# Attention and gated feed-forward block: batch 1 is projected ahead of the score steps, and the table of dense work is redrawn

**Trace summary.** The page is one execution under the profiler, slowest core; times in us unless marked ns, Lnnn a source line. Parts: engine busy times, 40 slices in busy tenths (PEclk is TensorE's granted clock), DMA queues, the critical chain, the costliest instruction groups (busy, mean ns, idle before and its releaser), DMA issues.

```text
span 256.2 us, 5298 instructions
## 1 busy us (share of the span) xinstructions
PE 220.3 (86%) x2058; PEld 167.0 (65%) x2058; DVE 170.6 (67%) x349; ACT 122.1 (48%) x239; POOL 126.4 (49%) x188
## 2 busy tenths in 40 slices
PE   6998499799799997969899899977998798978950
PEld 6998499677586784648676556555764456657830
DVE  7754338667788876848687877877678625465452
ACT  5553123765579654553655335544364335313322
POOL 4013026874789937876574343636526248123322
PEclk9999889999999999999999999999999989999996
DMA  6725901146720661000023901102000201100103
GB/s 224 270 61 153 256 6 36 50 117 190 212 86 6 198 187 50 1 1 3 5 83 79 229 6 42 44 1 85 1 5 0 84 3 41 41 0 3 41 0 123
DMA packets 14680, 19.36 MB, mean 76 GB/s; under 512 B 2496, under 2 KB 7872, under 8 KB 14656
## 3 DMA queue, kind: packets, MB, share of 16 engines
q1 hardware_dynamic: 14224, 18.84, 24.9%
q10 hardware_dynamic: 432, 0.20, 0.4%
HBM read 8.93 MB, written 2.10 MB: 43 GB/s over the span
## 4 chain that ended last, share of the span: by engine, by line
PE 53%; DVE 17%; POOL 9%; ACT 9%; issue 6%; DMA 4%; SPq 1%; ACTq 1%; POOLq 0%; DVEq 0%
PE acc L372 9%; PE o_ps L505 8%; PE acc L374 7%; PE acc L373 7%; PE score L463 6%; PE score L466 4%; PE st L485 3%; DMA x_tok<-in_wqkv 2%; DVE neg_max L822 2%; PE st L483 2%; DVE roped_cos L807 2%; POOL qk L1095 2%; POOL qk L1089 2%; DVE o_turn L839 2%; PE turn L521 2%
## 5 line engine op out<-in xcount | busy, mean ns | idle before, releaser
L822 DVE TENSOR_REDUCE neg_max<-score 128x2 f32<-128x512 f32 (+1 forms) x96 | 62.6, 679 | 34.4 <-PE score L466 34.2
L622 ACT ACTIVATE prob<-st 128x512 f32<-128x512 f32 x96 | 53.7, 594 | 52.6 <-PE st L485 50.3
L1109 POOL TENSOR_SCALAR_AFFINE_SELECT prob<-prob 128x512 f32<-128x512 f32 x64 | 40.9, 645 | 43.4 <-ACT prob L622 42.6
L463 PE MATMUL score<-k_aug,q_aug 96*128 96x128 bf16 (+1 forms) x256 | 44.4, 249 | 6.1 <-DMA k_aug<-part 4.8
L466 PE MATMUL score<-mask_b,ident_b 128*128 128x128 bf16 x256 | 42.2, 221 | 0.0
L463 PEld LDWEIGHTS score<-k_aug,q_aug 96*128 96x128 bf16 x256 | 25.2, 99 | 14.8 <-DMA k_aug<-part 5.4
L505 PE MATMUL o_ps<-prob,v_one 128*32 128x128 f32 (+1 forms) x512 | 28.1, 337 | 1.5 <-DVE o_turn L839 0.9
L466 PEld LDWEIGHTS score<-mask_b,ident_b 128*128 128x128 bf16 x256 | 25.3, 99 | 3.3
L372 PE MATMUL acc<-xT_hi,wq_hi 128*128 128x256 f32 x76 | 23.6, 311 | 1.4 <-DVE roped_cos L807 1.4
L505 PEld LDWEIGHTS o_ps<-prob,v_one 128*32 128x32 f32 x512 | 13.9, 110 | 15.5 <-issue 10.4
L373 PE MATMUL acc<-xT_lo,wq_hi 128*128 128x256 f32 x76 | 21.8, 286 | 0.0
(11 more groups left out here) (196 smaller groups left out, 511.7 us busy)
## 6 DMA issues: line engine op xcount, KB each, us to landing
q_aug<-part SPq DMA_DIRECT2D x21, 256.0 KB, 3.4
xT_raw<-in_xT SPq DMA_DIRECT2D x4, 512.0 KB, 4.6
x_tok<-in_x SPq DMA_DIRECT2D x4, 512.0 KB, 3.6
k_aug<-part SPq DMA_DIRECT2D x21, 64.0 KB, 3.0
raw<-in_wo SPq DMA_DIRECT2D x4, 256.0 KB, 3.5
raw<-in_wb SPq DMA_DIRECT2D x4, 256.0 KB, 3.8
out<-raw SPq DMA_DIRECT2D x4, 256.0 KB, 2.2
out<-xT_raw SPq DMA_DIRECT2D x4, 256.0 KB, 2.0
```

Source lines behind the costliest of these rows:

```text
L463: pe.matmul(score[use % 2][:, i * width:(i + 1) * width], q[0:ROWS, R * g + r, t * P:(t + 1) * P], k[0:ROWS, g, 0:width], start=True, stop ...
L622: act.activation(prob[:, i, n * 512:(n + 1) * 512], st[use % 2][:, :], ACT.Exp, scale=SCALE).then_inc(exp_done, 1)
L822: dve.tensor_reduce(neg_max[:, n % 2, at:at + heads, t], score[use % 2][:, :].rearrange("p (h k) -> p h k", h=heads), AX.X, ALU.max, negat ...
L1109: pool.affine_select(out=v, in_=v, compare_op=ALU.is_ge, fill=0.0, base=0, pattern=[[0, R], [1, P]], channel_multiplier=-1).then_inc(maske ...
```

**Old kernel.**

- time, median of 3: 258.81 us (258.81 to 260.74)
- profiled execution: 258.05 us, span 256.2 us
- granted TensorE clock, mean: 0.978
- TensorE busy: 220.3 us (86%)
- VectorE busy: 170.6 us (67%)
- ScalarE busy: 122.1 us (48%)
- GpSimd busy: 126.4 us (49%)
- DMA k_aug and q_aug to landing, median: 3.0 and 3.4 us

**Reference program.**

```python
q, k, v = split(x @ w_qkv.T)                    # x: 4 x 256 x 512; 32 query heads, 8 key heads, 16 wide
q, k = rope(q), rope(k)
a = softmax(causal(q @ k.T / 4)) @ v            # 4 query heads share one key head
y = layernorm(x + a @ w_o.T)
gate = softmax(y @ W_gate.T); thr = sigmoid(y @ W_thr + b_thr) * 0.125
w = max(gate - thr, 0); w = w / sum(w)          # 8 experts of rank 16
moe = einsum(einsum(y, A_w), w, B_w) * 2.0
out = layernorm(y + (y @ W_base.T + b_base) + moe)
```

**Patch.** Ten quarters of batch 1 (q10, q11, half of q12) are issued right behind batch 0, with 12 dummies instead of 130 behind them; the dummies of steps 4 and 10 (`keep_warm`) are dropped. In batch 0 the key and V go to two PSUM banks: the key has a semaphore of its own, and V is copied later. `x` of each batch has a place of its own (`x_home`), so its split no longer waits for the projection before it; batch 1's and 2's low parts are made by GpSimd. GpSimd takes the first residue of batch 0, VectorE the last two third parts. The queues of the key's transfers are changed. `PLAN` and the tables of steps beside it are redrawn, with the next batch's output projections ahead of the feed-forward.

```diff
-WAIT_WARM = 130
+WAIT_WARM = 12
-KEEP = 24
 PLAN = {
-    0: "q10.0 q10.1 | q10.2 q10.3", 1: "q11.0 q11.1 | q11.2 q11.3", 2: "q12.0 q12.1 | q12.2", 3: "q12.3 |",
-    5: "q20.0 q20.1 | q20.2", 6: "q20.3 q21.0 | q21.1", 7: "q21.2 q21.3 | q22.0", 8: "q22.1 | q22.2", 9: "q22.3 |",
-    11: "q30.0 q30.1 | q30.2", 12: "q30.3 q31.0 | q31.1", 13: "q31.2 q31.3 | w00.0", 14: "w00.1 w00.2 | w00.3",
-    15: "w01.0 w01.1 | w01.2", 16: "y00 w01.3 q32.0 | q32.1", 17: "q32.2 | q32.3", 18: "y01 a00.0 | a00.1",
-    19: "a00.2 a00.3 | f00.0", 20: "f00.1 f00.2 | f01.0", 21: "f01.1 | f01.2", 22: "h00 | f00.3", 23: "h01 | f01.3 w10.0",
-    24: "w10.1 w10.2 | w10.3", 25: "w11.0 w11.1 | w11.2", 26: "y10 w11.3 |", 27: "a10.0 | a10.1", 28: "y11 | w20.0 w20.1",
-    29: "a10.2 a10.3 | w20.2", 30: "w20.3 | w21.0 w21.1", 31: "w21.2 w21.3 | f10.0", 32: "h10 f10.1 f10.2 | f10.3",
-    33: "h11 f11.0 y20 f11.1 |", 34: "y21 f11.2 f11.3 |", 35: "a20.0 a20.1 a20.2 a20.3 w30.0 w30.1 |",
-    36: "w30.2 w31.0 w31.1 w31.2 |",
+    0: "q12.2 |", 1: "q12.3 | q20.0", 2: "q20.1 | q20.2", 3: "q20.3 q21.0 | q21.1", 4: "q21.2 | q21.3", 5: "q22.0 | q22.1",
+    6: "q22.2 | q22.3", 7: "q30.0 | q30.1", 8: "q30.2 | q30.3", 9: "q31.0 | q31.1", 10: "q31.2 | q31.3", 11: "w00.0 | w00.1",
+    12: "w00.2 w01.0 | w01.1", 13: "w01.2 |", 14: "w00.3 w01.3 |", 15: "| q32.0 q32.1", 16: "q32.2 | q32.3", 17: "y00 |",
+    18: "y01 a00.0 | a00.1", 19: "a00.2 a00.3 | w10.0", 20: "w10.1 | w10.2", 21: "w11.0 w11.1 | w11.2",
+    22: "h00 w10.3 | w11.3", 23: "h01 | f00.0 f00.1", 24: "f00.2 f00.3 | f01.0", 25: "y10 f01.1 f01.2 | f01.3",
+    26: "y11 a10.0 | a10.1", 27: "a10.2 a10.3 | w20.0", 28: "w20.1 | w20.2", 29: "w21.0 w21.1 | w21.2",
+    30: "h10 w20.3 | w21.3", 31: "h11 | f10.0 f10.1", 32: "f10.2 f10.3 f11.0 |", 33: "y20 f11.1 f11.2 f11.3 |",
+    34: "y21 a20.0 a20.1 |", 35: "a20.2 a20.3 w30.0 w30.1 |", 36: "w30.2 w31.0 w31.1 w31.2 |",
...
+HEAD = (("qkv", 1, 0), ("qkv", 1, 1))
+EVACUATED = {0: HEAD[1:]}
...
+        x_home = [(xT_hi[:, :, :], xT_lo[:, :, :]), (aT_hi[:, 1, :, :], aT_lo[:, 1, :, :]), (xT_hi[:, :, :], xT_lo[:, :, :])]
+        x_home += [tuple(y[:, :, :, :].rearrange("p t k q -> p (t k q)").rearrange("p (k s) -> p k s", k=KC) for y in (yT_hi, yT_lo))]
...
+        banks[("qkv", 1, 2)] = st[0]
...
+        def value_bank(b):
+            return bank(("qkv", b, 2)) if b else st[1]
@@ sync
             fill_first((0,), (0,))
+            load_xT(2)
             fill_first((1,), (0,))
             fill_first((0, 1), (1,))
-            sp.wait_ge(part_done[0], 3)
-            for s in range(len(K_PARTS)):
-                if K_PARTS[s] == 0:
-                    sp.dma_start(k_aug[0][s:ROWS:len(K_PARTS), :, :], part[0][:, R, :]).then_inc(aug_in[0], 16)
             fill_first((0, 1), (2,))
+            sp.dma_start(k_aug[0][K_PARTS.index(2):ROWS:len(K_PARTS), :, :], part[2][:, R, :]).then_inc(aug_in[0], 16)
@@ tensor
+            for task in HEAD:
+                for q in range(4):
+                    dense_quarter(task, q)
+            for q in range(2):
+                dense_quarter(("qkv", 1, 2), q)
             for _ in range(WAIT_WARM):
...
-                if j in (4, 10):
-                    keep_warm(("qkv", {4: 2, 10: 3}[j], 0))
@@ scalar
             qkv(0, 0)
+            x_high(1)
+            qkv(0, 1)
             split_first(0, 0)
-            qkv(0, 1)
+            qkv(0, 2)
+            split_first(0, 1)
             split_second(0, 0)
-            split_first(0, 1)
-            qkv(0, 2)
+            split_first(0, 2)
             split_second(0, 1)
-            split_first(0, 2)
             split_second(0, 2)
-            for n in (1, 2):
+            for n in (0, 1):
                 act.wait_ge(part_done[n], 3)
...
-            x_high(1)
+            qkv(1, 0)
+            value_copy(0)
+            x_high(2)
@@ vector
             rotate(1)
-            split_first(0)
             rotate_add(1)
             qkv(0, 2)
             rotate(2)
+            rotate_add(2)
             split_first(1)
-            rotate_add(2)
             split_first(2)
-            x_low(1)
+            split_second(1)
+            split_second(2)
+            qkv(1, 0)
@@ gpsimd
+            x_low(1)
+            split_first(0, 0)
             split_second(0, 0)
-            split_second(0, 1)
-            split_second(0, 2)
+            qkv(1, 0)
+            x_low(2)
```

More of the change, by code:

```diff
@@ L62 @@
 }
-SPLIT_STEP = {(1, 0): 2, (1, 1): 3, (1, 2): 5, (2, 0): 8, (2, 1): 9, (2, 2): 11, (3, 0): 14, (3, 1): 15, (3, 2): 19}
-FILL_STEP = {1: 5, 2: 11, 3: 20}
-CHUNK_STEP = (1, 2, 4, 5, 6, 7, 8, 10, 11, 12)
+HEAD = (("qkv", 1, 0), ("qkv", 1, 1))
+EVACUATED = {0: HEAD[1:]}
+SPLIT_STEP = {(1, 0): 0, (1, 1): 1, (1, 2): 2, (2, 0): 6, (2, 1): 7, (2, 2): 7, (3, 0): 14, (3, 1): 15, (3, 2): 18}
+FILL_STEP = {1: 3, 2: 11, 3: 20}
+CHUNK_STEP = (2, 3, 4, 5, 6, 7, 8, 9, 10, 12)
+X_HIGH_STEP, X_LOW_STEP = 3, 6
 KINDS = {"q": "qkv", "w": "wo", "y": "yT", "a": "adapt", "f": "ffn", "h": "hT"}
-X_TOK_STEP = (11, 20, 28, 33)
+X_TOK_STEP = (11, 17, 25, 33)
 def build(nc, xT, x, wqkv, wo, wb, ag, bw, bbase, bthr, tab, out):
@@ L153, in build @@
         v_step = sem("v_step")
+        k_full, rest_first = sem("k_full"), sem("rest_first")
         part_done = [sem(f"part_done{i}") for i in range(3)]
@@ L198, in dense_of, with evacuated @@
             return [task for late in (False, True) for task, q in pieces(j, late) if q == 3]
+        def evacuated(j):
+            return [*EVACUATED.get(j, ()), *dense_of(j - 1)]
         prologue = [("qkv", 0, i) for i in range(3)]
-        order = prologue + [t for j in range(STEPS + 1) for t in dense_of(j)]
+        order = prologue + list(HEAD) + [t for j in range(STEPS + 1) for t in dense_of(j)]
         order += [t for j in range(STEPS + 1) for late in (False, True) for t in turns(j, late)]
@@ L206, in nth @@
             return sum(t[0] in kinds for t in order[:order.index(task)])
-        begun = prologue
+        begun = prologue + list(HEAD) + [("qkv", 1, 2)]
         begun += [task for j in range(STEPS + 1) for late in (False, True) for task, q in pieces(j, late) if q == 0]
-        steady = [t for t in begun if t != ("qkv", 0, 2) and t[:2] not in (("ffn", 2), ("wo", 3), ("adapt", 3), ("ffn", 3))]
+        steady = [t for t in begun if t not in (("qkv", 0, 2), ("qkv", 1, 2)) and t[:2] not in (("ffn", 2), ("wo", 3), ("adapt", 3), ("ffn", 3))]
         banks = {t: accs[i % 2] for i, t in enumerate(steady)}
         banks[("qkv", 0, 2)] = o_ps
+        banks[("qkv", 1, 2)] = st[0]
         tail = [("wo", 3, 0), ("wo", 3, 1), ("ffn", 2, 0), ("ffn", 2, 1), ("adapt", 3, 0), ("ffn", 3, 0), ("ffn", 3, 1)]
@@ L259, in build @@
         chunk_step = {n: CHUNK_STEP[n - first_chunks] for n in range(first_chunks, len(chunks))}
-        first_step = {b: min(j for j in PLAN if f"q{b}0.0" in PLAN[j]) for b in (2, 3)}
         def copies(b):
@@ L299, in fill_first @@
                 for n in kinds:
-                    sp.wait_ge(part_done[n], tasks[-1] + 1)
+                    sp.wait_ge(part_done[n], 3 if n == 2 else tasks[-1] + 1)
                     for s in range(len(Q_PARTS)):
@@ L335, in _ @@
                         load_chunk(n)
+                if j == 0:
+                    load_xT(3)
                 for b in range(B):
-                    if b > 1 and j == max(first_step[b] - 4, 0):
-                        load_xT(b)
                     if j == X_TOK_STEP[b]:
@@ L394, in dense_quarter @@
                 if kind == "qkv":
+                    x_hi, x_lo = x_home[b]
                     if q == 0 and t == 0:
@@ L407, in dense_quarter @@
                             c = slice(tile * P, (tile + 1) * P)
-                            last = three(dst, wq_hi[:, k, c], wq_lo[:, k, c], xT_hi[:, k, :], xT_lo[:, k, :],
+                            last = three(dst, wq_hi[:, k, c], wq_lo[:, k, c], x_hi[:, k, :], x_lo[:, k, :],
                                          k == 0, k == KC - 1)
+                        if (b, t, q) == (0, 2, 1):
+                            last.then_inc(k_full, 1)
                     else:
@@ L412, in dense_quarter @@
                             c = slice((q - 2) * P, (q - 1) * P)
-                            last = three(acc[:, S + (q - 2) * P:S + (q - 1) * P], xT_hi[:, k, c], xT_lo[:, k, c],
+                            last = three(value_bank(b)[:, S + (q - 2) * P:S + (q - 1) * P], x_hi[:, k, c], x_lo[:, k, c],
                                          wq_hi[:, k, QK:QKV], wq_lo[:, k, QK:QKV], k == 0, k == KC - 1)
@@ L477, in scores_t @@
                     pe.wait_ge(ones, 2)
+                    pe.wait_ge(acc_free, nth(("qkv", 1, 2), EVAC) + 1)
+                if u == 0 and n == 1:
+                    pe.wait_ge(v_step, 1)
                 use = 3 * u + n
@@ L533, in turn @@
                     pe.transpose(turn_ps[:, 0:P], h_w[:, t, :], ident[:, :]).then_inc(turn_full, 1)
[L535 to L539, removed]
```

(71 more changed lines are left out.)

**After the run.** The edit saved 3.1% of the run time.

| | before | after |
|---|---|---|
| time, median of 6 | 258.81 us (257.05 to 260.74) | 251.16 us (249.47 to 254.02) |
| ratio, 95% interval | | 0.9688 (0.9641 to 0.9736) |
| span of the profiled execution | 256.2 us | 249.1 us |
| granted TensorE clock, mean | 0.978 | 0.946 |
| TensorE busy | 220.3 us | 216.1 us |

The account below looks back on a forecast made before the run. TensorE was taken to set the pace, busy 27.95 of 30 us in a middle stretch. Gains of 7.1 + 1 + 3.5 + 2.7, about 14 us, less a third lost to waits, left 10 us: 248.5 us, range 243.5 to 255.

Parts of the forecast that it names:

- the sum of 14 us: Whole kernel: 7.1 us projections, 1 us warm products, 3.5 us earlier first score, 2.7 us dummies; about 14 us gained.
- 7.1 us of projections leave the steps: Hole ahead of the steps: ten quarters of batch 1, 60 products, fill it, taking 7.1 us out of the steps.
- about 1 us more because these products run warm: First batch 1 products, slow before at 0.41 us against 0.28 later, now run warm: an estimated 1 us more.
- the first score 3 to 4 us earlier: Chain to the scores: V copy leaves, key moves ahead, another queue issues transfers; first score at 25.5 to 26.5 us.
- 2.7 us for the 48 dummies of steps 4 and 10: Steps 4 and 10: dropping 48 dummies gains 2.7 us, at 7.43 / 130 us each.
- the redrawn table only shifts work later on: Later steps: the redrawn table only shifts work, its last rows nearly the old ones; the serial tail stays.
- a third of the sum, over 4 us, lost to waits on the softmax chain and VectorE: Steps that had slack: a third of the sum is lost to softmax chain and VectorE waits, leaving 10 us.
- GpSimd just under TensorE: Middle stretch: GpSimd, already busy 24.20 of 30 us, gets two x residues and stays just under TensorE.
- The rival, a lower clock in idle stretches: GpSimd or later batches' transfers limit, idle TensorE drops its clock: some 263 us; slower by over 1% given 0.06.

**Why the prediction was right or wrong.**

The forecast was 248.5 us (243.5 to 255) against 258.81 before; the kernel takes 251.16 us, ratio 0.9688 (0.9641 to 0.9736). The direction and the range held; of the four terms that made up the sum of 14 us one held, and the 10 us left of it became 7.65. That the time still fell in the range is partly luck: three gains that were counted did not come, two of them were losses, and against that stood a third of the sum that had been taken off for other waits and 3.3 us from a table that was put at nothing.

**Main cause.** The gain is work that TensorE does in the hole ahead of the steps and, near the end, a table that leaves less behind step 31. What is missing to the forecast, 2.7 us, and more than that went to TensorE's lower clock behind the hole: with 96 dummies ahead of step 0 instead of 12 and nothing else, the kernel took 246.97 us, ratio to before 0.9527 (0.9462 to 0.9593), 4.2 us less than the 251.16 us of the change. In the profiles the changed kernel is 2.1 us behind at step 12 with seven more quarters done, wins 5.5 us from there to step 17, loses 0.9 until step 31, and wins 4.6 us after it: 7.1 us of span.

**Right, but not tried alone: 7.1 us of projections leave the steps.** TensorE runs the 60 products from 17.48 to 24.7 us at 0.12 us each, ahead of the steps. Their worth shows late, between steps 12 and 17, where the table has ten quarters instead of 15; at about 0.7 us each that is 3.5 of the 5.5 us won there, and the rest is not accounted for. In the old early table the first transpose would wait for a projection that stands behind it, because x of batch 3 now lies in its place. So the share of this term in the 7.65 us is read from step times, not measured.

**Wrong: about 1 us more because these products run warm.** The slow stretch did not go, it grew. TensorE runs 12 dummies until 25.6 us, is idle for 4.66 us, and the granted clock is 0.50 (1.2 GHz) from 30 to 40 us; before, the products were short again at 33.97 us. So other work runs slowly in their place. Keeping TensorE busy up to the first score held the clock at 1.00 and brought step 3 from 44.67 to 40.32 us. The cost was 4.2 us of the median, where a gain of 1 was booked; in the profiles the lead of the kernel with 96 dummies is 3.8 us at step 6, and 2 us more come by step 17, with two later falls of the clock that only the changed kernel's profile has. The Trainium skill, "TensorE: Matmul & The Clock Gate", section "What's actually happening", has the gate follow how busy TensorE has been recently. The traces agree in this, 1.00 behind 96 dummies and 0.50 behind 12; but the clock was 0.50 also from 35 to 40 us, with TensorE busy for all of the 5.00 us.

**Wrong: the first score 3 to 4 us earlier.** It came 0.84 us later, at 30.22 us; about 0.5 us of that was there already at the first rotation. Two steps of the forecast failed. First, the reordering was counted by the durations of before, without GpSimd in the way. GpSimd now makes batch 1's low part (2.55 us from 13.19 us) just as VectorE adds the first rotated query: 2.80 us instead of 0.69; the next addition takes 1.54 us beside GpSimd's residue. With that low part made by VectorE the first addition took 0.69 us, the first score stood at 27.99 us, and the kernel took 247.69 us, ratio 0.9572 (0.9505 to 0.964), though part of this is the clock, which stayed up in that run's start; with the same edit and 48 dummies the first score stood at 29.34 us. The Trainium skill, "SBUF — State Buffer", section "Who interferes with whom", says that a VectorE instruction with both inputs in SBUF contends with a GpSimd instruction that reads SBUF; the trace agrees, 2.80 us against 0.69 for the same addition. Second, the key's transfers were to be issued by another queue before the last residue existed. The residues were done at 22.09 us and ScalarE issued the five transfers from 22.13 us on, for 4.45 us. So the last part of the operands was ready at 23.02 us instead of 24.93, in spite of GpSimd, but the last issue started at 25.95 us instead of 25.67 and its transfer took 4.22 us instead of 3.66. Taking a 512 KB load from in front of it changed nothing (251.48 us); why the issues and the transfer take so long stays open.

**Wrong in sign, as far as it was tried: 2.7 us for the 48 dummies of steps 4 and 10.** The kernel before without them took 261.79 us, ratio 1.0115 (1.0078 to 1.0151). The dummies of step 4 stood in a wait for ScalarE, so nothing was won by step 5, and the clock then fell to 0.62 at 50 to 55 us, where it had been 1.00. That dropping them cost anything in the changed kernel is not shown. Its profile has 0.71 at 70 to 75 and 0.66 at 105 to 110 us, but with 96 dummies ahead of step 0, and none in steps 4 and 10 either, the clock was 1.00 in both places.

**Wrong: the redrawn table only shifts work later on.** From step 31 to the end every profiled kernel with the new table took 59.4 us. With the old table back from step 19, step 31 began at the same time (189.83 against 189.67 us), but the rest took 62.7 us, at the same clock: two quarters more, of about 0.7 us each, are left for the end, and TensorE's waits are 7.3 us instead of 6.0. The other 1.3 of the 4.6 us won there are a fall of the clock at about 205 us that the kernel before had. The medians, 253.3 and 251.16 us, point the same way, with intervals that overlap (0.9674 to 0.9837 and 0.9641 to 0.9736).

**Too large: a third of the sum, over 4 us, lost to waits on the softmax chain and VectorE.** From step 6 to step 12 both tables have 12 quarters, from step 17 to step 31 both have 32, and the clock is 1.00 in both stretches of the kernel before and of the changed kernel with 96 dummies. The latter takes 30.9 us against 30.7 before, and 73.6 against 72.7: about 1 us of such loss.

**GpSimd just under TensorE**: right for the steady steps (20.23 of 30 us busy at 70 to 100 us, less than the 24.20 of before). It hurt through what it did to VectorE instead. The rival, a lower clock in idle stretches, was the right danger with too small a place in the sum: it did not turn the result, but it took what was missing.

**What to carry to other kernels.**

Real work put in place of dummies saves only what still stands on the path, and dummies may be what keeps TensorE's clock up, inside a wait or ahead of it: take them out one place at a time and look at the granted clock behind each. When transfers move to another queue, look at what stands ahead of them in that engine's stream and at when the last one is issued, not only at when the data are ready. When work is moved to an engine that has time, check what the other engines do in the same microseconds, not only its busy share. A gain at the start is read at several later steps and at the end; here it was behind at step 12 and ahead at step 17.

**What the runs showed of the hardware.**

The length of one idle time did not tell whether TensorE's clock would fall. It fell behind 1.67 us, in the changed kernel with the low part on VectorE and 48 dummies, and stayed low for longer (0.64, 0.50 and 0.84 in the three stretches of 5 us from 30 us on) than behind 4.76 us before the change (0.66, then 1.00). Behind 2.46 us, with the low part on VectorE and 12 dummies, it stayed up. Behind the same 1.73 us ahead of the same product of step 8 it fell in the changed kernel (0.71 at 70 to 75 us) and not with 96 dummies ahead of step 0; and behind 1.68 us in step 4 of the kernel before it fell without the 24 dummies there and not with them.

A VectorE addition of 128x512 with both inputs in SBUF took 2.80 us (from 13.49 us) beside a GpSimd subtraction of 128x1024 that took 2.55 us (from 13.19 us), so it was held for nearly the whole of the other. In a profile this is a long instruction, not a wait.

In the changed kernel ScalarE's queue took 4.45 us to issue five transfers of 64 KB one behind the other, against 2.08 us for three in the kernel before; they landed 4.2 to 5.3 us after their issue, against 3.1 to 3.7 us.
